# Two sparse terms a step, and half of the slot logits moved into the recurrent steps

## The diff under test

- In steps 0 to 31 a step does half a sparse term as before. In steps 32 to 143 a step does a whole term, four products of 256 columns. From step 144 on there are none.
- In steps 148 to 227 the head and the logits of tokens 0 to 127 of all four batch elements are done: eight transposes in each of steps 148 and 149, moments and scaling in the steps behind them (the inverse roots by integer start and three refinements on VectorE), two transposes in each of steps 164 to 167, and in steps 175 to 222 two products of 512 columns a step. ScalarE drains the logits and VectorE takes their maxima.
- The phase behind the recurrence does the head and the logits of tokens 128 to 255 alone, 24 products of 512 columns per batch element, with eight transposes at its start in place of sixteen, and element 0 is normalised ahead of the others.
- The first GRU state is read from the condition that an earlier phase had loaded, in place of a load of its own at the start of the recurrent phase.

Tensors that outlast the recurrent phase:

```diff
-    k.w_ih = k.sb("w_ih", [P, KC, 3 * D])
-    k.w_hh = k.sb("w_hh", [P, KC, 3 * D])
+    k.w_both = k.sb("w_both", [P, 2 * KC * 3 * D])
+    k.w_ih, k.w_hh = (k.w_both[:, i * KC * 3 * D:(i + 1) * KC * 3 * D].rearrange("p (c n) -> p c n", c=KC) for i in range(2))
...
+    k.cond_chan = k.sb("cond_chan", [P, KC, B])
...
```

TensorE in the recurrent phase:

```diff
+            def sparse(pair, cs):
+
+                e, n = pair // NSC, pair % NSC
+                pe.wait_ge(s["val"], 2 * pair + 2)
+                if e == 0 and 2 * n >= EARLY_HOT:
+                    pe.wait_ge(s["hot"], 2 * n + 2 - EARLY_HOT)
+                if n == 0 and e >= 2:
+                    pe.wait_ge(s["sparse_out"], KC * (e - 1))
+                for c in cs:
+                    for part in range(2):
+                        p = pe.matmul(bank[SPARSE_BANK[e % 2]][:, c * D:(c + 1) * D], k.hot[:, 0, n, c * P:(c + 1) * P], values[:, pair % RING, part, :],
+                                      start=(n == 0 and part == 0 and c == 0), stop=(n == NSC - 1 and part == 1), skip_group_check=True)
+                    if c == KC - 1:
+                        p.then_inc(s["pair"], 1)
+
+            def early_tokens(d):
+
+                if 0 <= d < 2:
+                    pe.wait_ge(s["state"], P)
+                    pe.wait_ge(s["sparse_out"], KC * (E3 - 1 + d))
+                    for b in (2 * d, 2 * d + 1):
+                        for c in range(KC):
+                            p = pe.transpose(bank[SPARSE_BANK[d]][:, (b % 2) * D + c * P:(b % 2) * D + (c + 1) * P], k.steps[:, 1:1 + P, c * B + b, 2], k.ident[:, :])
+                        p.then_inc(s["xt"], 1)
+                if 16 <= d < 16 + B:
+                    b = d - 16
+                    pe.wait_ge(s["norm"], b + 1)
+                    if b >= 2:
+                        pe.wait_ge(s["uhi"], b - 1)
+                    pe.wait_ge(s["xc"], B)
+                    for c in range(KC):
+                        p = pe.transpose(bank[SPARSE_BANK[b % 2]][:, b // 2 * D + c * P:b // 2 * D + (c + 1) * P], k.normed[:, 2 * b, c * P:(c + 1) * P], k.ident[:, :])
+                    p.then_inc(s["ut"], 1)
+                m = t - LOGIT_AT
+                if 0 <= m < 3 * B * 4:
+                    g, third = m // 3, m % 3
+                    b, q = g // 4, g % 4
+                    if third == 0:
+                        pe.wait_ge(s["ulo"], B)
+                        if g >= 2:
+                            pe.wait_ge(s["drain"], g - 1)
+                        pe.wait_ge(s["mu_lo"], NSLOT // MU)
+                    for n in (2 * third, 2 * third + 1):
+                        c, (u, v) = n // 3, PAIRS[n % 3]
+                        p = pe.matmul(bank[SPARSE_BANK[g % 2]], k.unit_parts[:, u, c, 2 * b * P:(2 * b + 1) * P], k.mu_parts[v][:, c, q * 512:(q + 1) * 512],
+                                      start=(n == 0), stop=(n == 5))
+                    if third == 2:
+                        p.then_inc(s["log"], 1)
 
...
-                pair, c = t // 2, t % 2
-                e, n = pair // NSC, pair % NSC
-                if e == 0 and 2 * n >= EARLY_HOT:
-                    pe.wait_ge(s["hot"], 2 * n + 2 - EARLY_HOT)
-                pe.wait_ge(s["val"], 2 * pair + 2)
-                if n == 0 and e:
-                    pe.wait_ge(s["sparse_out"], (e - 1) * 2 + c + 1)
-                for part in range(2):
-                    p = pe.matmul(bank[SPARSE_BANK[c]][:, 0:D], k.hot[:, 0, n, c * P:(c + 1) * P], values[:, pair % RING, part, :],
-                                  start=(n == 0 and part == 0), stop=(n == NSC - 1 and part == 1))
-                if c == 1:
-                    p.then_inc(s["pair"], 1)
-                elif n == NSC - 1:
-                    p.then_inc(s["half"], 1)
+                if t < 2 * NSC:
+                    sparse(t // 2, (t % 2,))
+                elif t - NSC < E3 * NSC:
+                    sparse(t - NSC, range(KC))
+                else:
+                    early_tokens(t - FREE)
...
```

ScalarE in the recurrent phase, called at the end of each step with `t - FREE` (`FREE` is 148, `LOGIT_AT` 175):

```diff
+            def early_tokens(d):
+
+                if 0 <= d < B:
+                    act.wait_ge(s["xt"], d // 2 * 2 + 2)
+                    act.activation(k.junk[:, d, :], bank[SPARSE_BANK[d // 2]][:, d % 2 * D:(d % 2 + 1) * D], ACT.Copy).then_inc(s["xc"], 1)
+                if 16 <= d < 16 + B:
+                    b = d - 16
+                    act.wait_ge(s["ut"], b + 1)
+                    act.activation(k.unit_parts[:, 0, :, 2 * b * P:(2 * b + 1) * P], bank[SPARSE_BANK[b % 2]][:, b // 2 * D:(b // 2 + 1) * D].rearrange("p (c n) -> p c n", c=KC),
+                                   ACT.Copy).then_inc(s["uhi"], 1)
+                if 20 <= d < 20 + B:
+                    b = d - 20
+                    act.wait_ge(s["norm"], b + 1)
+                    act.activation(squares[:, :], k.normed[:, 2 * b, 0:D], ACT.Square, accum_out=sqsum[:, b:b + 1]).then_inc(s["sq"], 1)
+                m = t - LOGIT_AT - 3
+                if 0 <= m < 3 * B * 4 and m % 3 == 0:
+                    g = m // 3
+                    b, q = g // 4, g % 4
+                    act.wait_ge(s["log"], g + 1)
+                    act.wait_ge(s["l2"], 1)
+                    if b == 1 and q == 0:
+                        act.wait_ge(s["norm"], B)
+                    if b == 3 and q == 0:
+                        act.wait_ge(s["unit"], NSLOT // MU)
+                    act.activation(k.even_logit[b][:, q * 512:(q + 1) * 512], bank[SPARSE_BANK[g % 2]], ACT.Copy, scale=k.l2[:, 0, b:b + 1]).then_inc(s["drain"], 1)
 
             for t in range(S):
                 q, j = t // BLK % 2, t % BLK
...
```

VectorE in the recurrent phase, called at the start of each step:

```diff
-            dve.wait_ge(s["load"], 16)
-            first = h_init[:, :, :].rearrange("p c b -> p (c b)")
+            first = k.cond_chan[:, :, :].rearrange("p c b -> p (c b)")
...
+            def early_tops(i):
+                g, half = i // 2, i % 2
+                b, q = g // 4, g % 4
+                dve.wait_ge(s["drain"], g + 1)
+                ch.mark(dve.tensor_reduce(k.chunk_top[:, b, 2 * q + half:2 * q + half + 1], k.even_logit[b][:, q * 512 + half * 256:q * 512 + (half + 1) * 256], AX, ALU.max))
+
+            def early_tokens(t):
+
+                d = t - FREE
+                if 2 <= d < 2 + B:
+                    early_moments(d - 2)
+                if d == 6:
+                    early_spread()
+                if 7 <= d < 7 + B:
+                    early_shifted(d - 7)
+                if 11 <= d < 16:
+                    next(roots[0])
+                    next(roots[0])
+                if 16 <= d < 16 + B:
+                    early_normed(d - 16)
+                if 20 <= d < 20 + B:
+                    early_unit_lo(d - 20)
+                if d == 24:
+                    dve.wait_ge(s["sq"], B)
+                if 24 <= d < 29:
+                    next(roots[1])
+                    next(roots[1])
+                if d == 29:
+                    early_scale()
+                m = t - LOGIT_AT - 4
+                if 0 <= m < 3 * B * 4 and m % 3 < 2:
+                    early_tops(m // 3 * 2 + m % 3)
+                if m == 3 * B * 4:
+                    ch.wait()
+                    ch.link(dve.tensor_reduce(k.even_top[:, :], k.chunk_top[:, :, :], AX, ALU.max))
+                    ch.mark(dve.tensor_scalar(k.even_neg[:, :], k.even_top[:, :], -1.0, None, ALU.mult))
+
+            roots = [inverse_root(dve, ch, rstd[:, :], spread[:, :], tmp[:, :]), inverse_root(dve, ch, k.l2[:, 0, :], sqsum[:, :], tmp[:, :])]
...
```

The phase behind it, TensorE and then ScalarE:

```diff
-            def logits(b, g):
-
-                j, q = g // NQ, g % NQ
-                i = 2 * b + j
+            def logits(b, q):
+
+                i, n = 2 * b + 1, NQ * b + q
                 if q == 0:
-                    pe.wait_ge(s["unit_lo"], i + 1)
-                if NL * b + g >= 2:
-                    pe.wait_ge(s["drained"], NL * b + g - 1)
+                    pe.wait_ge(s["unit_lo"], b + 1)
+                if n >= 2:
+                    pe.wait_ge(s["drained"], n - 1)
                 for c in range(KC):
-                    for n, (u, v) in enumerate(PAIRS):
-                        t = pe.matmul(bank[g % 2], k.unit_parts[:, u, c, i * P:(i + 1) * P], k.mu_parts[v][:, c, q * 512:(q + 1) * 512],
-                                      start=(c == 0 and n == 0), stop=(c == KC - 1 and n == 2))
+                    for p, (u, v) in enumerate(PAIRS):
+                        t = pe.matmul(bank[q % 2], k.unit_parts[:, u, c, i * P:(i + 1) * P], k.mu_parts[v][:, c, q * 512:(q + 1) * 512],
...
-                for j in range(2):
-                    for c in range(KC):
-                        t = pe.transpose(bank[b][:, j * D + c * P:j * D + (c + 1) * P], k.steps[:, 1 + j * P:1 + (j + 1) * P, c * B + b, 2], k.ident[:, :])
+                for c in range(KC):
+                    t = pe.transpose(bank[STATE_BANK[b]][:, c * P:(c + 1) * P], k.steps[:, 1 + P:1 + 2 * P, c * B + b, 2], k.ident[:, :])
                 t.then_inc(s["t"], 1)
             channels(0)
```

(197 more changed lines are left out.)

168 lines of the change are left out of this document (66 added, 102 removed).

## What the kernel has to compute

```python
# block 3: a GRU over the 256 tokens, then a soft mixture of 16 experts x 128 slots
def cell(h, x):
    gi = x @ W_ih + b_ih
    gh = h @ W_hh + b_hh
    r = sigmoid(i_r + h_r); z = sigmoid(i_z + h_z)
    n = tanh(i_n + r * h_n)
    return (1.0 - z) * n + z * h            # 256 of these, one after the other
x_ln = (x - mean) / sqrt(var + 1e-5) * gamma + beta      # x: the GRU's states
x_n = _l2norm(x_ln, -1) * scale
logits = einsum('bnd,des->bnes', x_n, _l2norm(mu, 0))    # 256 tokens x 2048 slots
dispatch = softmax(logits, axis=1)
combine = softmax(logits.reshape(B, N, E * S), axis=-1)
slot_in = einsum('bnd,bnes->besd', x_ln, dispatch)
h = gelu(einsum('besd,edh->besh', slot_in, W1) + b1)
slot_out = einsum('besh,ehd->besd', h, W2) + b2
out = einsum('bsd,bns->bnd', slot_out, combine)
# block 4: 8 experts, each W plus 2048 sparse terms that depend on weights alone
contrib = segment_sum((xt[:, cols] * vals).T, rows)
```

## Baseline

| | before |
|---|---|
| median of 3 executions | 905.87 us |
| profiled execution, its own time | 905.53 us |
| its span | 903.8 us |
| mean granted TensorE clock | 0.741 |
| PE busy | 830.4 us (92%) |
| DVE / ACT / POOL busy | 553.1 / 388.6 / 179.6 us |
| first and last start of the 256 state scans (L1284) | 181.4 and 601.8 us |

### Profiler output for the unedited kernel

How to read it: one execution, slowest core, us unless ns; L and a number is a source line. 1 busy time by engine, 2 the same in 40 slices (tenths; PEclk the granted TensorE clock), 3 DMA queues, 4 the chain that set the end, 5 groups by cost and what they waited for, 6 DMA issues and landing times. The chain is left out here.

```text
span 903.8 us, 31850 instructions
## 1 busy us (share of the span) xinstructions
PE 830.4 (92%) x13064; PEld 602.0 (67%) x13067; DVE 553.1 (61%) x2118; ACT 388.6 (43%) x1683; POOL 179.6 (20%) x365
## 2 busy tenths in 40 slices
PE   6677897899999999999999999977698999998998
PEld 4566544777787788778877887653366565766654
DVE  7999789655555554444444444456666666566487
ACT  5777566533333333333333333334535363653411
POOL 1000000022322236664222222236000000000100
PEclk9999799955555555555555555557799999999999
DMA  9400000000000000000000000012000000000000
GB/s 302 168 1 0 1 0 1 14 3 4 3 3 4 3 4 3 3 3 3 4 3 4 3 4 3 4 53 84 1 1 2 2 1 1 1 1 1 1 24 24
DMA packets 10443, 16.75 MB, mean 19 GB/s; under 512 B 2969, under 2 KB 8329, under 8 KB 9866
## 3 DMA queue, kind: packets, MB, share of 16 engines
q1 hardware_dynamic: 10152, 14.91, 5.0%
q10 hardware_dynamic: 162, 0.01, 0.0%
HBM read 13.87 MB, written 1.05 MB: 17 GB/s over the span
## 5 line engine op out<-in xcount | busy, mean ns | idle before, releaser
L1179 PEld LDWEIGHTS psum<-parts,w_hh_parts 128*128 128x128 f16 x8192 | 240.8, 104 | 91.6 <-DVE parts L1283 89.8
L1179 PE MATMUL psum<-parts,w_hh_parts 128*128 128x4 f16 (+1 forms) x8192 | 260.9, 168 | 4.4 <-DVE parts L1283 2.5
L1123 POOL TENSOR_SCALAR values<-hot,w_ih 128x256 f16<-128x256 f16 x256 | 122.2, 479 | 266.2 <-DVE parts L1287 217.3
L1221 PE MATMUL psum<-values,hot 128*128 128x256 f16 x512 | 170.2, 436 | 0.0
L1241 ACT ACTIVATE r_gate<-psum 128x8 f32<-128x8 f32 x256 | 46.1, 180 | 237.4 <-PE psum L1179 237.4
L1280 DVE TENSOR_TENSOR_SCAN n_in<-r_gate,psum 128x24 f32<-128x24 f32 x256 | 52.1, 203 | 124.9 <-ACT r_gate L1241 124.7
L1283 DVE TENSOR_TENSOR_SCAN parts<-k_gate,steps 128x24 f16<-128x24 f32 x256 | 54.6, 213 | 82.9 <-ACT steps L1248 82.9
L615 PE MATMUL psum<-w,w_ih_parts 128*128 128x64 f16 (+2 forms) x612 | 89.3, 306 | 0.7 <-PEq L627 0.7
L1221 PEld LDWEIGHTS psum<-values,hot 128*128 128x128 f16 x512 | 75.7, 181 | 0.0
L367 PE MATMUL psum<-hit,ones_bf 128*128 128x64 bf16 x1024 | 49.5, 201 | 17.8 <-DVE hit L482 17.7
L1246 ACT ACTIVATE k_gate<-psum 128x8 f32<-128x8 f32 x256 | 46.3, 181 | 37.5 <-PE psum L1179 0.2
(11 more groups left out here) (340 smaller groups left out, 1252.3 us busy)
## 6 DMA issues: line engine op xcount, KB each, us to landing
w<-in_w_dram SPq DMA_DIRECT2D x2, 1024.0 KB, 8.5
mu_unit<-in_mu_dram SPq DMA_DIRECT2D x1, 2048.0 KB, 15.7
bw<-in_bw_dram SPq DMA_DIRECT2D x2, 1024.0 KB, 18.7
moe_w<-in_moe_w_dram SPq DMA_DIRECT2D x2, 1024.0 KB, 6.2
x_tok<-in_x_dram SPq DMA_DIRECT2D x4, 256.0 KB, 3.4
x_chan<-in_x_chan_dram SPq DMA_DIRECT2D x1, 1024.0 KB, 8.8
out_dram<-junk SPq DMA_DIRECT2D x8, 128.0 KB, 1.7
w_ih<-in_w_ih_dram SPq DMA_DIRECT2D x1, 768.0 KB, 6.9
```

Source lines behind the costliest of these rows:

```text
L1123: pool.tensor_scalar(values[:, pair % RING, part, :], k.hot[:, 1, n, :], gated_parts[:, part, n, e:e + 1], 0.0, ALU.mult, ALU.add).then_in ...
L1179: return pe.matmul(out, w, state, start=False, stop=last, skip_group_check=True)
L1221: p = pe.matmul(bank[SPARSE_BANK[c]][:, 0:D], k.hot[:, 0, n, c * P:(c + 1) * P], values[:, pair % RING, part, :], start=(n == 0 and part = ...
```

## On the chip

The edit cost 2.5% of the run time.

The changed kernel takes 929.27 us, the median of four executions, beside 905.54 us, the median of four executions of the kernel before: a ratio of 1.0254 (95% interval 1.0233 to 1.0276). One of the four took 948.69 us with a mean granted clock of 0.722 where the others had 0.773 to 0.779; the ratios here leave out such slower executions, of variants too. What follows compares lengths of stretches in the profiled executions.

A forecast was written before the change was run, and what follows sets the result against it. A four-engine chain sets the recurrent step, with TensorE only just fitting its other work at 1.2 GHz. 905.9 + 57 - 29 = 934 us, called 930 for overlap; 8 times in 10 between 911 and 944.

The forecast's parts named there:

- the recurrence 57 us longer: In the recurrence: 53 us from added columns in 160 steps, plus about 4 us from transposes, moments and roots.
- 29 us saved outside of it: Outside the recurrence: fewer logit products, element 0's earlier work and the state's load together save 29 us.
- 4 us taken off the sum of 934 for overlap: Whole kernel: the sum of 934 us lowered to 930, as products may overlap a little better than counted.
- That a chain sets the step, and that TensorE had only about 0.09 us free in it: Recurrent steps: a chain through all four engines sets 1.65 us a step, leaving TensorE about 0.09 us free.
- A full step grows by 0.33 us: Steps 32 to 143: 512 added columns cost 0.43 us at 1.2 GHz, 0.09 us is free, about 0.33 us remains.
- The clock stays at 1.2 GHz: Recurrence: the granted clock stays at 0.50, as before with TensorE called busy all the time.
- The rival: Full steps: added columns raise the clock to 2.4 GHz, the 53 us vanish, near 880 us; faster by over 0.2%: 0.16.
- The transposes, moments and roots in the recurrence add 4 us: Recurrence, between the sparse and the logit steps: this moved work adds about 4 us.
- The 24 logit products less per element save 12 us for elements 1 to 3: Behind the recurrence: 5.3 us less per element at 2.4 GHz, 15.8 us for three, 12 counted because they filled gaps.
- Element 0's logits and exponential save 10 us: Behind the recurrence, element 0: 24 products less save about 8 us, the exponential done early 2 us.
- Its shorter way to the first logit saves 6 us: Element 0, start of the phase behind the recurrence: the way to the first logit, 11.6 us before, shortens by about 6.
- The state's load saves 1.5 us: Start of the recurrent phase: the first state's load saves about 1.5 us.

## Afterwards

### Why the prediction was right, and where its terms were not

The main cause of the slower time is the doubled sparse work in 112 of the 256 recurrent steps. Those steps took 225.3 us in place of 184.0, 41.3 us more, and with that part of the change alone, on the kernel before, they took 225.2 us and the kernel 946.33 us. The rest of the change won back 18 us of the profiled span, 2 of them ahead of the recurrence and 16 behind it. (A full step below is one of the 112 with a whole sparse term, four products of 256 columns, the steps 32 to 143 of 256; the logit steps are 175 to 222.)

The forecast had the mechanism of the loss, but that 930 us met the measured 929.27 so closely is luck. It had the recurrence 57 us longer, and it was 41.5, and it had 29 us saved outside of it (its terms add up to 29.5), and 18 were: errors of 16 and 11 us to opposite sides, and 4 us taken off the sum of 934 for overlap.

- **That a chain sets the step, and that TensorE had only about 0.09 us free in it: right, and less was free.** After the change the state's scan is done at 302.5 us in a step where the sparse products go on to 303.0. Full steps whose scan was not held up took 2.03 us (four of them 8.1 us), and 1.63 with half of the sparse products left out. So of the 0.43 us that were put in only about 0.03 found room (an estimate from these figures).
- **A full step grows by 0.33 us: near, 0.40 at 1.2 GHz, from TensorE's columns.** Steps 48 to 95 took 2.04 us each on average. A second limit lies behind the columns. GpSimd makes two values in a full step where it made one, and in every second of most full steps its work on the slots' means then falls on VectorE's scan that makes the next state, which takes up to 0.68 us in place of 0.21. With all four products this added about 0.01 us a step (2.04 beside 2.03): a step of 2.50 us was followed by one of 1.62. With the products halved and the values not, nothing covered it, and steps 48 to 95 took 1.81 us on average beside 1.63 ahead of that work; with the values halved too, 1.66. That is why the halved products gave back 25 of the 41 us and not all. In one such step the scan took 0.61 us behind a subtraction of 0.67 us on GpSimd. The Trainium skill, "SBUF — State Buffer", section "SBUF: two separate sides", says that a GpSimd operation that reads SBUF and a VectorE operation with two SBUF inputs take one pair of ports in turn, each for a whole instruction; the trace agrees, as the scan, which started 0.11 us after GpSimd's subtraction had, ended 0.05 us after that subtraction's end.
- **The clock stays at 1.2 GHz: the step that failed.** It did in most of the full steps, but for 17 and 7 us in the profiled execution, in which a full step took about 1.8 us on average; without those the 112 steps would have taken 112 x 2.04 = 228 us (an estimate). In the logit steps the clock rose, and was at 2.4 GHz for 68 us. The forecast gave the logits 48 x 0.33 = 16 us; they cost nothing, 78.8 us beside 79.0. With five of six logit products left out the clock stayed at 1.2 GHz, the same steps took 79.4 us and the kernel 929.32. In the traces of three variants, which have these steps unchanged behind other full steps, the clock stayed at 1.2 GHz through them and they took 97.3 us, 18 more than before: the price was right for the clock that it assumed.
- **The rival, that the added columns raise the clock to 2.4 GHz in the full steps, and the time ends near 880 us: not in this kernel, and yet real.** With every sparse product issued twice the clock was at 0.99 in all of them, and they took 217.1 us, 8 us less than with half as many. But the higher clock alone would not have taken the whole growth away: in the spell of 17 us at 2.4 GHz, with the four products as they are, eight full steps took 14.3 us, 0.15 us a step more than before: 1.58 us where the next state's scan took 0.21 us, and 1.75 to 2.10 where GpSimd's work held it up. For 112 steps that is about 17 us (an estimate).
- **The transposes, moments and roots in the recurrence add 4 us: 0.7**, in the steps 144 to 174 (51.6 us beside 50.8); all steps but the 112 took 0.2 us more together.
- **The 24 logit products less per element save 12 us for elements 1 to 3: they saved 5.5.** The stretch from one element's mixture to the next took 46.9 and 47.1 us in place of 50.2 and 50.2. Each lost 24 products of 0.22 us, 5.3 us, and gained 3.0 to 3.3. The chain of waits in these stretches was nearly all TensorE before; after, 7.8% of it is VectorE making the low parts of the exponentials (L2175), and the share of "issue" went from 5.6 to 9.6%. So the logit products had covered such waits; this is argued from the chains of waits by line over two elements, before and after, below, and no run tried it. The first stretch, up to element 0's mixture, got 0.8 us longer. The clock was at 1.2 GHz from 664 to 674 us, around its start, behind idle times of TensorE, the last of 4.3 us, and again for 3.4 us behind 6 us in which TensorE was busy for 3.4; that this is the 0.8 us was not tried.

```profile
by line: PE psum L1632 21.7%; PE psum L1570 21.0%; PE psum L1533 19.0%; PE psum L1602 7.3%; PE psum L1620 6.7%; PE psum L1556 6.6%; PE psum L1584 6.2%; issue 5.6%; PE psum L1615 2.6%; DVE steps L1996 1.3%; DVE mu_unit L2043 1.2%; PE psum L1
```

```profile
by line: PE psum L1789 17.3%; PE psum L1727 16.5%; issue 9.6%; DVE hot L2175 7.8%; PE psum L1777 7.4%; PE psum L1759 5.6%; PE psum L1741 5.0%; PE psum L1713 4.7%; PE psum L1690 3.0%; PE psum L1772 2.9%; DVE slot_out L2218 2.8%; DVE w_hh_par
```

- **Element 0's logits and exponential save 10 us: 3.5. Its shorter way to the first logit saves 6 us: 6.1** from the start of the phase behind the recurrence (6.8 from the last state scan). The 24 logit products behind the recurrence ran partly at 1.2 GHz, and TensorE stood idle for 3.5 us among them, for a drain that stands behind the other elements' inverse root on VectorE. Four small VectorE instructions up to there took 0.97 to 1.75 us in place of about 0.16, each until one of four GpSimd operations of 1.96 us ended. The timeline after:

```profile
644.72 7.83 POOL L1630 TENSOR_SCALAR pick_e<-ident 16x2048 f16<-16x2048 f32 x4
...
648.64 0.16 DVE L1086 TENSOR_TENSOR tmp<-rstd,var 128x3 f32<-128x3 f32 x1
...
648.84 1.74 DVE L1088 SCALAR_TENSOR_TENSOR tmp<-tmp,rstd 128x3 f32<-128x3 f32 x1
...
650.81 1.75 DVE L1086 TENSOR_TENSOR tmp<-rstd,var 128x3 f32<-128x3 f32 x1
...
655.04 0.61 PE L1690 MATMUL psum<-mu_hi,x_chan 128*128 128x512 f16 x1 [3.51 <-DVE steps L2143]
```

- **The state's load saves 1.5 us: 1.7 of the 2.1** that the kernel was ahead at the first state scan. From the start of VectorE's last operation of the phase ahead of the recurrence (L981) to that scan took 5.0 us before and 5.2 with the sparse terms alone changed, both with the load, and 3.4 us in the changed kernel.

### What to carry to other kernels

Before work is moved into the gaps of a latency chain, count the gap in columns at the clock that the profile grants there: here at most 0.09 us was free, and 0.43 us was put in. Look at every partner that the moved work feeds, as well: an engine off the chain that is made to do twice as much can meet the chain's own instructions at a shared port, and this shows only once nothing longer covers it (here 0.01 us a step with all the products, 0.18 with half of them). And what is taken out of a stretch where TensorE is always busy gives back only part of its time (here 3.2 of 5.3 us an element) if it had been covering other engines' work.

### What the runs showed of the hardware

That the profile calls TensorE busy says little of its clock. In the 112 steps with four sparse products of 256 columns it is called busy for 222 of 225 us and was granted 0.50, with spells of 17 and 7 us at 1.0; in the same steps with eight such products it was granted 0.99. Doubling the products made these steps 8 us shorter. The Trainium skill, "TensorE: Matmul & The Clock Gate", section "What's actually happening", has these two levels and says that activity releases the throttle; the traces agree, with the addition that in the kernel before, products of 4 to 256 columns kept coming for 420 us, with TensorE called busy all the time, and the clock stayed at 1.2 GHz. The same logit steps ran at 0.93 on average in 78.8 us in the changed kernel and at 0.50 in 97.3 us in three variants whose full steps differ; what decides between the two stays open.
